# The queue that carries one third of the weight reloads in a mixture-of-experts feed-forward stage

## What was changed

One entry of a table of three changes: the bf16 reloads into buffer 1 of `f_wgu` and of `f_wdb` are issued by SyncE instead of GpSimd, at the same place of the program order and behind the same waits. 49 reloads of each kind move. The loads of the first block, with their conversion from f32, stay with GpSimd.

```diff
@@ -367,7 +367,7 @@
                 WBSEM = ("dwba", "dwbb", "dwbc")
                 DBSEM = ("ddba", "ddbb", "ddbc")
-                WQUEUE = ("sync", "gpsimd", "sync")
+                WQUEUE = ("sync", "sync", "sync")
                 t1 = SB(ctx, f"f{tag}_t1", [128, 1024], F32)
```

## The program it belongs to

```python
def ffn(x, router_w, wg_r, wu_r, wd_r, wg_s, wu_s, wd_s):   # 16 routed experts, mid 256; 2 shared, mid 512
    gs = einsum('td,ndm->tnm', flat, wg_s); us = einsum('td,ndm->tnm', flat, wu_s)
    out = einsum('tnm,nmd->td', silu(gs) * us, wd_s)
    probs = softmax(flat @ router_w)
    weights, indices = top_k(probs, 2)
    comb = sum(one_hot(indices, 16) * (weights / weights.sum())[..., None], axis=1)
    g = einsum('td,edm->tem', flat, wg_r); u = einsum('td,edm->tem', flat, wu_r)
    h = silu(g) * u * comb[:, :, None]
    return out + einsum('tem,emd->td', h, wd_r)

x = x + 0.5 * ffn(layernorm(x))
x = x + attention(layernorm(x))      # 16 heads, 2048 keys, position bias, gated output
x = x + 0.5 * ffn(layernorm(x))      # the same weights as the first
```

## The kernel as it stood

| what | value |
|---|---|
| three executions | 4024.98, 3792.21, 4019.54 us (median 4019.54) |
| profiled execution, its own time | 3795.87 us |
| its span, the slowest core of 8 | 3794.3 us |
| TensorE matmul busy (PE) | 2748.1 us, 72% |
| VectorE, ScalarE, GpSimd busy (DVE, ACT, POOL) | 1108.5, 1014.1, 233.6 us |
| queue q1 (issued by SyncE) | 239.16 MB, 21.0% of the 16 DMA engines' span |
| queue q0 (issued by GpSimd) | 129.69 MB, 19.1% |
| mean granted TensorE clock of the 8 cores | 0.872 to 0.876 |

### Profiler output for the unedited kernel

How to read it: one execution, slowest core, us unless ns; L and a number is a source line. 1 busy time by engine, 2 the same in 40 slices (tenths; PEclk the granted TensorE clock), 3 DMA queues, 4 the chain that set the end, 5 groups by cost and what they waited for, 6 DMA issues and landing times. The chain is left out here.

```text
span 3794.3 us, 36250 instructions; the slowest of 8 cores (3764.8 to 3794.3 us)
## 1 busy us (share of the span) xinstructions
PE 2748.1 (72%) x12680; PEld 1178.0 (31%) x12680; DVE 1108.5 (29%) x2412; ACT 1014.1 (27%) x1035; POOL 233.6 (6%) x363
## 2 busy tenths in 40 slices
PE   0235667989989736676676777756528989999896
PEld 0112223434434312222222222223213434444443
DVE  2331101303123204445445345432413213031220
ACT  2300000101011045556557557541031101010110
POOL 0011100000000000010010000010000000000000
PEclk9567888999999958888898787889858999999998
DMA  3069987644445322323343332222106546444545
GB/s 113 2 98 166 183 172 176 199 136 153 144 150 172 95 30 58 62 53 67 56 68 58 54 56 56 46 42 23 11 12 164 148 139 200 136 166 139 163 156 177
DMA packets 207457, 407.87 MB, mean 107 GB/s; under 512 B 59904, under 2 KB 109312, under 8 KB 207120
## 3 DMA queue, kind: packets, MB, share of 16 engines
q1 hardware_dynamic: 75696, 239.16, 21.0%
q0 software_dynamic: 122352, 129.69, 19.1%
q10 hardware_dynamic: 9232, 36.70, 3.3%
HBM read 405.00 MB, written 40.37 MB: 117 GB/s over the span
## 5 line engine op out<-in xcount | busy, mean ns | idle before, releaser
L560 PE MATMUL f_p<-hf,f_wgu 128*128 128x512 bf16 x2560 | 606.6, 392 | 121.8 <-DMA f_wgu<-wu_r 80.6
L637 PE MATMUL f_p<-f_pall,f_wdb 128*128 128x512 bf16 x2560 | 580.6, 391 | 89.5 <-DMA f_wdb<-wbf_scr 35.9
L571 PE MATMUL f_p<-hf,f_wgu 128*128 128x512 bf16 x2560 | 578.7, 379 | 0.0
L1097 ACT ACTIVATE at_pexp<-at_ps,at_ngm 128x1024 bf16<-128x1024 f32 x512 | 531.4, 1112 | 106.0 <-PE at_ps L1066 92.1
L1117 DVE TENSOR_TENSOR at_pt<-at_pexp,at_e 128x512 bf16<-128x512 bf16 x1024 | 386.1, 421 | 271.9 <-ACT at_pexp L1097 249.0
L591 ACT ACTIVATE f_gs<-f_p 128x1024 bf16<-128x1024 f32 x160 | 163.7, 1023 | 1060.5 <-PE f_p L560 1060.4
L1046 PE MATMUL at_ppr<-at_pt,at_vtm 128*65 128x512 bf16 x1024 | 342.4, 451 | 74.1 <-DVE at_pt L1117 74.0
L560 PEld LDWEIGHTS f_p<-hf,f_wgu 128*128 128x128 bf16 x2560 | 255.3, 100 | 448.5 <-issue 167.0
L637 PEld LDWEIGHTS f_p<-f_pall,f_wdb 128*128 128x128 bf16 x2560 | 254.5, 100 | 415.6 <-issue 132.8
L599 DVE TENSOR_TENSOR f_t<-f_p,f_bc 128x1024 f32<-128x1024 f32 x128 | 156.8, 1225 | 698.1 <-PE f_p L571 698.1
L571 PEld LDWEIGHTS f_p<-hf,f_wgu 128*128 128x128 bf16 x2560 | 250.1, 98 | 302.4
(11 more groups left out here) (108 smaller groups left out, 1447.3 us busy)
## 6 DMA issues: line engine op xcount, KB each, us to landing
f_wgu<-wbf_scr SPq DMA_DIRECT2D x91, 1024.0 KB, 6.0
f_wgu<-wbf_scr POOLq DMA_DIRECT2D x49, 1024.0 KB, 5.6
f_wdb<-wbf_scr SPq DMA_DIRECT2D x91, 512.0 KB, 3.7
f_bc<-comb_scr SPq DMA_DIRECT2D x128, 256.0 KB, 6.0
f_wdb<-wbf_scr POOLq DMA_DIRECT2D x49, 512.0 KB, 4.0
wbf_scr<-f_wgu SPq DMA_DIRECT2D x20, 1024.0 KB, 9.1
at_e<-etab_scr SPq DMA_DIRECT2D x32, 608.0 KB, 4.3
at_e<-etab_scr ACTq DMA_DIRECT2D x32, 608.0 KB, 4.2
```

What stands on the lines that cost most here:

```text
L560: pg=pg, tb=tb: h.matmul(pg[:, mc * 512: mc * 512 + 512], wgu[buf][:, c * 256 + mc * 128: c * 256 + mc * 128 + 128], hf[:, c * S + tb * TB ...
L571: pu=pu, tb=tb: h.matmul(pu[:, mc * 512: mc * 512 + 512], wgu[buf][:, 2048 + c * 256 + mc * 128: 2048 + c * 256 + mc * 128 + 128], hf[:, c ...
L637: mc=mc, po=po, col=col, u=u: h.matmul(po[:, col: col + 512], wdb[buf][:, mc * 1024 + dch * 128: mc * 1024 + dch * 128 + 128], p_all[:, u ...
L1097: hh=h_: h.activation(out=pexp[:, (q % 2) * 2048 + half_i * 1024: (q % 2) * 2048 + half_i * 1024 + 1024], in_=p_s[:, half_i * 1024: half_i ...
```

## Expected

TensorE was taken to set the pace in the seven blocks reloading bf16 weights, except at the down stage's end. 3792 less 36 (waits) and 8 (lower clock) gave about 3748 us; predicted 3750, likely 3730 to 3790 us.

## On the chip

The kernel now needs 0.79% less time.

| what | before | after |
|---|---|---|
| ten executions each, median | 3799.99 us | 3770.42 us |
| lowest | 3787.14 us | 3757.77 us |
| profiled execution, span of the slowest core | 3794.3 us | 3757.3 us |
| median span of its 8 cores | 3778.8 us | 3749.4 us |
| GpSimd busy (POOL) | 233.6 us | 172.8 us |

The ratio of the times is 0.9921, with a 95% interval of 0.9896 to 0.9945: the kernel is 0.8% faster, some 30 us of 3796 (21 to 39 us). The ratios of this document leave out executions disturbed by a lower clock, which the plain medians and highest times contain.

What follows compares the result with a forecast made beforehand.

Steps and rivals of the forecast that it cites:

- The main cause: Down-stage ends: SyncE issues the next block's 1 MB loads at 3063.52, before GpSimd issues unit 19's 512 KB at 3067.05.
- The last unit lands before it is needed once the order is right: Down-stage end: in one queue unit 19 lands in 3.7 us, before units 17 and 18 (6.9 us) are through.
- All waits together are 35.9 us: Five block ends with a block behind them: TensorE's waits for down weights, 35.9 us, about 7.2 us each.
- About 2 us at each end for the unit that ran at the lower clock after the wait: Five block ends: unit after the wait took 5.66 instead of 3.46 us; some 2 us each, 10 us, 8 in the sum.
- The doubt that the low clock might only move behind the transposes: After the block ends: part of the low clock may move to matmuls behind the transposes; 8 us counted of 10.
- The next block's loads start later at no cost: Next block's gate and up loads: start 3.5 us later, needed some 25 us later, so cost nothing.
- GpSimd's freed time is worth nothing: GpSimd in the reloading blocks: nothing waits for its freed time there, so the gain is nothing.
- The rival, that one queue can't feed the down stage: Down stage: at 4.7 us a unit, loses 18 us a block, ending near 3870 us; slower by over 2%: 0.04.

## Afterwards

### Why the prediction was right, and which term was too large

The main cause, as forecast: in the kernel before, TensorE stood at the end of five down stages, those of the seven reloading blocks that have another block behind them, for the weights of the last unit, 512 KB for the last 16 of 320 matmuls, since SyncE had issued the next block's gate and up weights, 1 MB a unit, 3.5 us ahead of GpSimd's issue of that last unit. The last unit's weights then took 10.4 us from issue to landing in the median, and 4.0 us once the change had put both in one queue in the order of need. The five stages took 70.5 us each after; before, they had taken 21.6 to 45.9 us more than that in the sum of a core, median 31.2. That is the measured gain, some 30 us by the ratio of 0.9921 and 29.4 us by the median core span. It is shown from both sides: with the queues left as they were and SyncE's loads for the next block held back until the last unit but two was done, the kernel took 0.9892 of the time (0.985 to 0.994) and the waits were gone but for 0.4 us on one core; with all reloads on SyncE but in the old order it took 1.0003 (0.997 to 1.004), and the waits were back.

- **The last unit lands before it is needed once the order is right.** Right. TensorE waited for it on no core of the changed kernel. It landed 3.5 to 5.9 us after its issue, within the 6.9 us of slack that the two units before it give (3.46 us each).
- **All waits together are 35.9 us.** Mis-sized. It was read from the slowest core of one execution, and that core had the longest waits. The same row on the eight cores gave 14.6 to 35.9 us, median 23.8. The slowest core isn't slow for good: the first, untouched block alone took 379.1 to 395.2 us in that execution, and in other executions of the kernel before cores 1, 2, 3, 4 and 7 came last. So the gain in the metric was near that of the typical core, not that of the slowest one. This term is 12 us too large and makes most of the 14 us by which the forecast gain of 44 us (3792 to 3748) exceeds the 30 us of the ratio.
- **About 2 us at each end for the unit that ran at the lower clock after the wait.** Right: five times 2 us was cut to 8 us in the sum, as part of the low clock might move to later matmuls. The excess of a core less its waits is 31.2 - 23.8 = 7.4 us in the medians, 1.5 us an end, and 45.9 - 35.9 = 10.0 us on the slowest core. The doubt that the low clock might only move behind the transposes found no support: groups of 16 matmuls that took 5.30 and 6.55 us against 3.61 do stand there after, but such groups stood there before too (4.91, 6.35, 6.46 us), and the gate and up stages' sum stayed, 988.6 and 989.2 us.
- **The next block's loads start later at no cost.** Right, with less room than the forecast's 25 us: in the changed kernel the next block's first unit was needed 19.6 us after its weights were issued, and they landed in 8.7 us at most. The gate and up stages didn't get longer.
- **GpSimd's freed time is worth nothing.** Right: its busy time fell by 60.8 us, and the variant that only holds SyncE back, with the reloads left on GpSimd, gained as much.
- **The rival, that one queue can't feed the down stage.** It didn't happen. One queue brought 512 KB in 3.9 us, and no unit fell behind although that is more than a unit's 3.46 us, so one transfer must begin before the last has landed: each of the seven down stages took 70.5 us, the length that the last blocks had before.

The attention stage is 6.6 us longer in the median core of the changed kernel's profile. Nothing ties this to the change: the stage's code is the same, the variant with all reloads on SyncE in the old order has 1554.4 us, the other variants 1548.0 to 1559.1 us, with the order right or wrong, and the cores of one execution lie between 1548.5 and 1567.2 us. Why this profile has the most was not found. The ratio can't tell 0.990 from 0.992 either: moving the down reloads alone gave 0.9896, the whole change 0.9921, and the intervals overlap.

The Trainium skill, "DMA: Bandwidth & Descriptors", section "Queues, rings and completion order", states that each DMA engine takes turns between the queue rows that have work, packet by packet. No run here shows single packets taking turns, but the run that issued both loads at the same moment in two queues fits it: 9.65 us for the urgent tile, beside 4.0 us in the median when nothing of the next block was ahead. The same page, section "Issuing engines are not separate DMA queues", says that transfers started by different engines interleave on the same 16 DMA engines; here those of SyncE and of GpSimd did, two of 1 MB by SyncE landing in 15.1 us in the median while the 512 KB of GpSimd, needed first, took 14.5 us.

### What to carry to other kernels

When the next stage's prefetch and this stage's last loads go through different engines, look at which is issued first in the timeline: here the engine that had no wait of its own left ran ahead, and its queue had 67.3% of the DMA engines' time in the 18 us up to the urgent tile's landing. Put the urgent load first in the same queue, or hold the prefetch back until the urgent one is nearly in (here 3.5 us after its issue); here either brought about 1%, and merely issuing both at the same moment kept more than half of the loss. And read a wait that is to be removed on all cores, not on the slowest alone: in all five profiles here that have these waits, the slowest core was the one with the longest.

### What was not expected of the hardware

- The waits from the same collision differed by a factor of 2.5 between cores with the same program (14.6 to 35.9 us). The loss was larger at the first end (median 9.4 us) than at the others (5.5 to 6.2 us). What makes some cores' tiles later was not tried.
- The forecast had it, but it is easily missed: a wait of some 5 us at TensorE cost a further 1.5 us: the 16 matmuls behind it took 5.66 us on the slowest core instead of 3.46 us. The granted clock over the stretch of 3060 to 3090 us there was 0.83 of full speed, so for part of it at the lower of its two levels, 1.2 GHz, after it had been 0.98 over 2865 to 3000 us.
